# First layer of a two-layer transformer kernel: a buffer of squares for each token tile, and the second norm's turning and eviction moved up one eighth of a pass

### What does this kernel compute?

```python
h = modulate(rmsnorm(x, norm1_w), sh_msa, sc_msa)
q, k, v = split(h @ qkv_w.T)              # 16 heads of 16
q, k = rmsnorm(q, q_norm_w), rmsnorm(k, k_norm_w)   # over the 16 of each head
q, k = rope(q), rope(k)                   # 12 of the 16 elements are rotated
x = x + g_msa * (softmax(q k^T / 4) v @ proj_w.T + proj_b)
h2 = modulate(rmsnorm(x, norm2_w), sh_mlp, sc_mlp)
x = x + g_mlp * ((silu(h2 @ w1.T) * (h2 @ w3.T)) @ w2.T)   # 682 hidden, padded to 768
```

### Which lines change?

`sq` becomes a buffer of its own with a part for each token tile. The square of a tile then waits only for the head sum of the same tile in the pass before, and no longer for the feed-forward's use of `t1`. Turning the second norm's result (TensorE) and its modulated eviction (ScalarE) move from eighth 7 to eighth 6; on TensorE they stand ahead of the downward product, on ScalarE behind the kept maxima.

```diff
-        sq = t1[:, 1, :]
+        sq = sb("sq", [P, TT, 512])
...
                     if u == 6:
                         for m in first(e):
                             maxima_T(m, 0)
+                        for m in first(b):
+                            turned("h2T", m, xn2, xn2_ok)
                         for m in first(d):
                             down_first(m)
                     if u == 7:
                         for m in first(b):
-                            turned("h2T", m, xn2, xn2_ok)
                             hidden(m, 0)
                             hidden(m, 1)
...
             def raw_heads(n, t):
                 bank = filled(act, "qk", n, t)
-                act.wait_ge(hss_ok.sem, hss_ok.at(n, t))
-                act.wait_ge(a_ok.sem, a_ok.at(n - 4, 2))
-                a.activation(sq[:, :], bank[:, :], ACT.Square, scale=0.25).then_inc(sq_ok.sem, 1)
+                act.wait_ge(hss_ok.sem, hss_ok.at(n - 1, t + 1))
+                a.activation(sq[:, t, :], bank[:, :], ACT.Square, scale=0.25).then_inc(sq_ok.sem, 1)
...
                     if u == 6:
                         for m in first(e):
                             keep_maxima(m, 0)
+                        for m in first(b):
+                            modulated(m, "h2T", h2, h2_ok, 4)
                     if u == 7:
                         for m in first(b):
-                            modulated(m, "h2T", h2, h2_ok, 4)
                             gate(m, 0)
...
             def head_sums(n, t):
...
-                v.tensor_reduce(hss[:, t, :], sq[:, :].rearrange("p (h d) -> p h d", d=16), AX.X, ALU.add).then_inc(hss_ok.sem, 1)
+                v.tensor_reduce(hss[:, t, :], sq[:, t, :].rearrange("p (h d) -> p h d", d=16), AX.X, ALU.add).then_inc(hss_ok.sem, 1)
```

### What did one profiled run look like?

How to read it: one execution, slowest core, us unless ns; L and a number is a source line. 1 busy time by engine, 2 the same in 40 slices (tenths; PEclk the granted TensorE clock), 3 DMA queues, 4 the chain that set the end, 5 groups by cost and what they waited for, 6 DMA issues and landing times.

```text
span 998.5 us, 17349 instructions
## 1 busy us (share of the span) xinstructions
PE 899.0 (90%) x6512; PEld 667.5 (67%) x6512; DVE 592.4 (59%) x1441; ACT 436.6 (44%) x1166; POOL 130.3 (13%) x129
## 2 busy tenths in 40 slices
PE   4737889999898999899899999999999999999896
PEld 1325556767676776576686787787777877877675
DVE  4775786867767642466556466565665665655610
ACT  2215434343344334344345544646556446465421
POOL 1221221211122110010100101001110010010101
PEclk8868889999999999899999999999999999999999
DMA  8140000000000000000001101001000000010100
GB/s 305 63 174 2 12 2 1 17 2 17 17 2 17 1 17 1 16 1 2 16 1 43 64 1 34 1 1 33 1 28 6 1 32 2 1 32 1 32 1 32
DMA packets 12546, 25.74 MB, mean 26 GB/s; under 512 B 2040, under 2 KB 7184, under 8 KB 11952
## 3 DMA queue, kind: packets, MB, share of 16 engines
q1 hardware_dynamic: 12464, 24.63, 7.3%
HBM read 22.46 MB, written 2.16 MB: 25 GB/s over the span
## 4 chain that ended last, share of the span: by engine, by line
PE 77%; DVE 8%; issue 7%; ACT 6%; POOLq 0%; POOL 0%; DVEq 0%
PE T L470 13%; PE T L321 9%; PE V L424 6%; PE T L344 6%; PE R L487 6%; PE R L453 6%; PE T L333 5%; PE T L478 4%; PE T L357 4%; PE T L302 3%; PE V L407 2%; ACT pt L806 2%; PE R L412 2%; PE T L294 2%; PE R L470 2%
## 5 line engine op out<-in xcount | busy, mean ns | idle before, releaser
L470 PE MATMUL T<-h,ffn 128*128 128x256 f32 x576 | 137.5, 393 | 14.9 <-issue 11.6
L470 PEld LDWEIGHTS T<-h,ffn 128*128 128x128 f32 x576 | 111.7, 197 | 33.1 <-issue 16.9
L806 ACT ACTIVATE pt<-T,negb 128x256 f32<-128x256 f32 x256 | 118.1, 477 | 31.0 <-DVE negb L1052 30.9
L321 PE MATMUL T<-h,wqkv 128*128 128x256 f32 x512 | 122.2, 382 | 1.9 <-ACT pt L806 1.9
L1074 DVE TENSOR_TENSOR qk<-T,qk 128x512 fp32r<-128x512 f32 x64 | 44.3, 692 | 128.7 <-ACT qk L773 128.7
L818 ACT COPY osb<-V 128x256 f32<-128x256 f32 x80 | 30.0, 375 | 199.0 <-PE V L424 179.8
L1049 DVE TENSOR_REDUCE negm<-T 128x2 f32<-128x512 f32 x128 | 82.2, 683 | 42.9 <-PE T L333 42.9
L321 PEld LDWEIGHTS T<-h,wqkv 128*128 128x128 f32 x512 | 92.7, 191 | 12.4 <-issue 2.1
L796 ACT ACTIVATE pt<-T 128x512 f32<-128x512 f32 x128 | 66.1, 603 | 74.4 <-PE T L391 74.4
L1043 DVE TENSOR_REDUCE nm<-T 128x2 f32<-128x512 f32 x128 | 79.0, 681 | 29.1 <-PE T L368 24.5
L1061 DVE TENSOR_SCALAR pt<-pt,rinv 128x256 f32<-128x256 f32 x256 | 88.9, 410 | 2.2
(11 more groups left out here) (133 smaller groups left out, 1307.6 us busy)
## 6 DMA issues: line engine op xcount, KB each, us to landing
g<-gates SPq DMA_DIRECT2D x24, 256.0 KB, 3.3
wqkv<-in_W_qkv SPq DMA_DIRECT2D x1, 3072.0 KB, 10.1
X<-in_x SPq DMA_DIRECT2D x8, 256.0 KB, 10.3
ffn<-in_W SPq DMA_DIRECT2D x2, 1024.0 KB, 6.0
out<-X SPq DMA_DIRECT2D x8, 256.0 KB, 2.4
wqkv<-in_adaT SPq DMA_DIRECT2D x2, 768.0 KB, 6.1
wqkv<-in_W_mod SPq DMA_DIRECT2D x2, 768.0 KB, 9.0
wo<-in_W_out SPq DMA_DIRECT2D x1, 1024.0 KB, 12.3
```

What stands on the lines that cost most here:

```text
L321: ins = mm(bank[:, q * NTOK:(q + 1) * NTOK], wqkv[1][:, k, c:c + P], h[:, n % 2, k, :], start=(k == 0), stop=(k == FT - 1))
L470: ins = mm(bank[:, j * NTOK:(j + 1) * NTOK], ws[:, k, c:c + P], h2[:, k, :], start=(k == 0), stop=(k == FT - 1))
L806: ins = a.activation(weight(n, 2 * u + hh)[:, c], bank[:, c], ACT.Exp, bias=negb[:, u % 2, hh, t:t + 1], scale=SCALE[1], accum_out=rsum[:, ...
```

### How fast was the old version?

| | us |
|---|---|
| median of 3 runs | 1002.21 |
| lowest, highest run | 1000.89, 1002.72 |
| profiled execution | 1000.28, span 998.5 |
| TensorE (PE) busy | 899.0 (90%) |
| VectorE (DVE) busy | 592.4 (59%) |
| ScalarE (ACT) busy | 436.6 (44%) |
| GpSimd (POOL) busy | 130.3 (13%) |
| mean granted TensorE clock | 0.962 |

### What happened to the run time?

New time over old: 0.9744, so faster.

| | before | after |
|---|---|---|
| median of 4 runs, us | 1001.55 | 976.25 |
| lowest, highest, us | 1000.24, 1002.72 | 975.16, 977.66 |
| profiled execution, span, us | 1000.28, 998.5 | 977.66, 975.9 |
| PE busy, us; span less busy | 899.0; 99.5 | 899.6; 76.3 |
| mean granted clock | 0.962 | 0.965 |

The changed kernel is 25.3 us faster: ratio 0.9744, 95% interval 0.9724 to 0.9764. In the profiled executions the difference is 22.6 us, and all of it is idle time of TensorE, which fell by 23.2 us; the busy time rose by 0.6 us.

A forecast was written before the change was run, and what follows sets the result against it. TensorE was taken to set the first layer's pace; 19 us of removed waits plus 3 of slow clock less 2 of new waits gave 20 us off 1002.2, so 982 us, range 974 to 991.

The forecast's parts named there:

- The step from the rows of one pass to a shorter pass: Steady first-layer pass: bank wait 1.47 us and hidden-product wait 1.16 us go, so 44.7 us loses 2.63 and takes 42.1.
- the room that was claimed: Steady first-layer pass: VectorE, busy 32.5 of 44.7 us, has room for a pass 2.63 us shorter.
- The overlap of the layers: Where the layers overlap: longest hidden-product wait, 4.60 us; behind it 16 matmuls took 6.05 us rather than 3.69.
- the removed waits: First layer: TensorE's waits of 7.4 us for the bank and 11.6 us ahead of the hidden product go, 19.0 in all.
- The 2 us of new waits: Against the gain, an estimated 2 us returns as new waits for VectorE.
- The term of the clock: Overlap and first passes: an estimated 3 us of stretches at a lower granted clock come back, 2.36 us of it in the overlap.
- The way to the other side: Downward product's bank waits for an exponential, VectorE's head norms limit the pass; 2.63 us reappear, 1003 us; same given 0.04.

### Why was the prediction right, and where its sum was not?

**The main cause.** The kernel is 25.3 us faster (1001.55 to 976.25) because TensorE, which sets the pace of the first layer, no longer waits in two places of each pass. ScalarE held the second token tile's square for 5.03 us until VectorE had summed the first tile's squares from the one shared buffer, and so held a PSUM bank that the scores needed: 1.47 us of TensorE. And the hidden product stood directly behind the turning of the norm whose eviction it needs: 1.16 us. A steady pass took 44.70 us before and 42.01 after, at the same 41.5 us of TensorE work. With separate buffers alone the pass took 43.16 us and the kernel 988.29; with the move alone 43.53 and 983.59 (the kernel before took 1003.16 beside them). In the profiled executions, 17.4 us came off before the first layer's last passes meet the second layer, 9.4 us off that overlap, and 4.2 us were lost behind it.

**The step from the rows of one pass to a shorter pass was right.** The forecast was 1.47 + 1.16 = 2.63 us off a pass of 44.7, so 42.1; measured was 42.01. VectorE had the room that was claimed: it is busy 31.9 us of the new pass, and none of TensorE's waits in the two touched places is for it. That each wait goes by itself the forecast only assumed; the two halves, run alone, showed it (1.54 and 1.17 us).

**The overlap of the layers was right in kind.** The forecast counted a wait of 4.60 us there and 2.36 us of slow matmuls behind it. With the turning and eviction moved in the first layer's last two passes only, the kernel took 991.43 us instead of 1003.16, and its profiled span fell by 9.4 us. The wait went, and the 16 matmuls took 3.62 us. In the changed kernel about 2.2 us came back as two waits for ScalarE (0.83 us and 1.38 us).

**The term that was too small is that of the removed waits.** The forecast took 19.0 us of them and 2 us of new ones, so 17 us less idle time; TensorE's idle time fell by 23.2 us. The sum had been read from 100 to 450 us alone. Outside of it lay a wait of 2.76 us ahead of the hidden product of the first layer's last pass, at 484 us, a bank's wait of 0.95 us at 93 us, and one of 1.35 us at 58 us. The last stands in the trace as "issue", behind a second square that ScalarE held for 4.54 us, and of the six kernels profiled it is gone in the three with separate buffers and there in the three without. In the kernel before:

```profile
56.80 0.60 ACT L763 ACTIVATE t<-T 128x512 f32<-128x512 f32 x1 [4.54 <-issue]
...
57.97 0.81 PE L368 MATMUL T<-qk 32*128 32x256 f32 x16 [1.35 <-issue]
```

These three come to 5.1 of the 6.2 us. The rest is within what the stretch up to 84 us lost of idle time (3.05 us) only because slower matmuls filled it. The 2 us of new waits were about right, but they are waits for ScalarE; the forecast had named VectorE.

**The term of the clock was wrong in size.** The forecast gave 3 us of slow-clock time back. In the overlap 4.0 us did come back: 2.4 in the 16 matmuls behind the removed wait, the rest in two products ahead of it (2.79 to 1.97 us, 6.25 to 5.42). With separate buffers alone those two were as fast with the wait still there, so their part is not the work of the removed wait. But the profiled execution lost 1.86 us at 502 to 577 us, 2.31 us in the last 90 us and 1.96 us before 84 us, and busy time ended 0.6 us higher. The lost time lies in work that the change does not touch: behind the same wait of 1.99 us the next 4 us ran at a granted clock of 1.00 before and 0.57 after. The medians differ by 2.7 us more than the two profiled spans, because the profiled execution before was 1.3 us faster than its median and the one after, the slowest of its four, 1.4 us slower. Executions of one kernel differ by more: the kernel before took 999.32 us at a mean granted clock of 0.962 and 1005.17 us at 0.957 on one chip. The forecast of 982 us thus rests on two errors in opposite directions, some 6 us of idle time and some 4 us of clock, as far as the profiled spans go. That it came within 6 us of the result is in part luck.

**The way to the other side hardly came.** The forecast named one: the turned norm takes the downward product's bank, which must then wait for an exponential, and VectorE's head norms limit the pass. The downward product did have to wait for an exponential in the bank it now claims, but once, for 0.83 us, in the overlap. In steady passes it did not wait. VectorE's chain of head norms did not limit the pass.

**What stays open.** Why the second layer and the end lost clock in the changed kernel's profile, and in that of its variant with the turning behind the downward product (the last stretches again at 1.6 and 2.2 us more), but in none of the other profiled executions, was not tried. The idle times there are the same in all of them, so it is where in time they fall, or chance. The four runs of each kernel do not decide it: the mean granted clock was 0.965 or 0.966 for the changed kernel, 0.965 to 0.971 for its variant, and 0.968 to 0.970 with the move alone. So it is not shown why the medians of the two parts sum to 34.4 us and both together gave 25.3.

### What carries over to other kernels?

Look on an engine that seems idle enough for an instruction that waits on a third engine while it holds a buffer that the busy engine needs: ScalarE was busy 18 us of 44.7, and its one shared scratch buffer still cost TensorE 1.5 us a pass. A round trip to another engine belongs behind a product that does not depend on it; the product of 5.4 us covered an eviction of 1.06 us with 3.5 us to spare. And before such waits are summed, follow them through the whole span, the first passes and the place where two stages overlap included: the waits there were longer (4.60 and 2.76 us against 1.16), and slow matmuls followed them. The order in the program matters there as well: most of the 4.60 us was ScalarE's four exponentials ahead of the eviction, and its own wait for VectorE ahead of those.

The Trainium skill, "Trainium Architecture — The Big Picture", section "Inside one NeuronCore", says that each engine runs its own instruction stream and that engines meet only through semaphores. The trace agrees: ScalarE stood for 5.03 us at the square, and the bank's copy stood behind it, though all that the copy itself waits for from VectorE, a rotation of the pass before, was done at 225.99, 37 us earlier.

### What did the runs show of the hardware?

In these traces the granted clock drops from the upper to the lower of its two levels (2.4 and 1.2 GHz) behind some idle stretches, but the same idle stretch does not always bring it. Behind 4.60 us of idle the following 16 matmuls took 6.05 us in the kernel before (mean granted clock 0.61 over them) and 5.38 us in the one with separate buffers alone (0.68), against 3.62 us at full clock. Behind 1.99 us of idle at the same instruction, with TensorE busy at full clock for the 3 us ahead of it in both kernels, eight matmuls took 1.08 us before and 1.97 us after. The same 6512 matmuls kept TensorE busy for between 891.5 and 899.6 us in the profiled executions of six kernels that differ only in the parts of this change, so a difference of some 8 us or less between two single profiles needs to be split into idle and busy time before it is explained, and by stretches: where TensorE waits for others anyway, as before 84 us in the changed kernel (1.96 us more busy, 3.05 us less idle), slower matmuls turn idle time into busy time and cost less than they seem to.

The Trainium skill, "TensorE: Matmul & The Clock Gate", section "What's actually happening", describes a gate that sets the array's clock to one of two levels by how busy it has lately been. By that rule, removing idle time should also shorten the matmuls behind it; the trace agrees in the overlap (6.05 to 3.62 us), while the sum over the span does not show it (busy time 899.0 and 899.6 us).
